# TensorE's pass loop written out in a two-layer graph attention kernel

**Profiler page.** How to read it: one execution, slowest core, us unless ns; L and a number is a source line. 1 busy time by engine, 2 the same in 40 slices (tenths; PEclk the granted TensorE clock), 3 DMA queues, 4 the chain that set the end, 5 groups by cost and what they waited for, 6 DMA issues and landing times.

```text
span 1139.3 us, 33303 instructions
## 1 busy us (share of the span) xinstructions
PE 1068.5 (94%) x13096; PEld 921.7 (81%) x13096; DVE 928.9 (82%) x1834; ACT 825.5 (72%) x691; POOL 1.6 (0%) x8
## 2 busy tenths in 40 slices
PE   6979898999989898989999999998998998999996
PEld 2439898999989898989654449998998998999442
DVE  3867999899999999998688147997897898878676
ACT  1259999989898989898144249887886888694451
POOL 0000000000000000000000000000000000000000
PEclk9989999999999899999999999999999999999999
DMA  8871111011110101110311012001000100000412
GB/s 344 335 276 39 41 39 40 39 40 40 39 40 26 38 17 40 39 41 2 121 65 75 37 42 73 20 20 40 20 20 22 34 25 21 20 20 18 132 56 91
DMA packets 21148, 70.97 MB, mean 62 GB/s; under 512 B 2848, under 2 KB 3744, under 8 KB 16384
## 3 DMA queue, kind: packets, MB, share of 16 engines
q1 hardware_dynamic: 20992, 68.66, 16.4%
HBM read 60.07 MB, written 8.59 MB: 60 GB/s over the span
## 4 chain that ended last, share of the span: by engine, by line
PE 68%; DVE 15%; issue 7%; ACT 5%; DMA 2%; DVEq 1%; ACTq 0%; SPq 0%; POOL 0%
PE psum L1049 38%; PE psum L1041 8%; PE psum L1012 6%; DVE arena L738 5%; ACT steps L451 5%; PE psum L1118 4%; PE psum L1045 4%; PE psum L1182 2%; PE psum L1159 2%; DVE num L760 2%; PE psum L1083 2%; DVE step_v L710 2%; DVE arena L750 1%; DMA arena<-adjT 1%; DMA feat<-xT 1%
## 5 line engine op out<-in xcount | busy, mean ns | idle before, releaser
L451 ACT ACTIVATE steps<-arena,thr_unit 128x1024 uint8<-128x1024 f32 (+1 forms) x464 | 669.3, 1517 | 16.8 <-DVE arena L738 15.0
L1049 PE MATMUL psum<-arena 128*128 128x100 bf16 (+1 forms) x9216 | 643.2, 227 | 15.4 <-DVE arena L750 7.1
L1049 PEld LDWEIGHTS psum<-arena 128*128 128x128 fp8e4 x9216 | 607.1, 98 | 18.3 <-issue 17.0
L738 DVE SCALAR_TENSOR_TENSOR arena<-steps,near 128x256 uint32<-128x256 uint32 (+1 forms) x464 | 247.2, 538 | 41.2 <-ACT steps L451 31.8
L1041 PE MATMUL psum<-arena 128*128 128x200 bf16 x1536 | 242.2, 252 | 30.6 <-issue 17.0
L1045 PE MATMUL psum<-arena,near 128*128 128x100 bf16 x1536 | 228.5, 210 | 0.0
L1041 PEld LDWEIGHTS psum<-arena 128*128 128x128 fp8e4 x1536 | 152.2, 99 | 33.0 <-issue 32.5
L750 DVE TENSOR_SCALAR arena<-arena 128x256 uint32<-128x256 uint32 (+1 forms) x416 | 142.0, 341 | 31.8 <-DVE arena L738 21.8
L1045 PEld LDWEIGHTS psum<-arena,near 128*128 128x128 fp8e4 x1536 | 151.6, 99 | 0.2 <-issue 0.2
L760 DVE TENSOR_REDUCE num<-psum 128x132 f32<-128x396 f32 (+1 forms) x256 | 131.9, 562 | 23.9 <-PE psum L1045 11.1
L1012 PE MATMUL psum<-w_proj,feat 128*128 128x512 f32 x256 | 115.4, 606 | 11.5 <-DMA feat<-xT 11.0
(11 more groups left out here) (76 smaller groups left out, 515.8 us busy)
## 6 DMA issues: line engine op xcount, KB each, us to landing
arena<-adjT SPq DMA_DIRECT2D x16, 1024.0 KB, 10.6
arena<-rows SPq DMA_DIRECT2D x16, 1024.0 KB, 4.7
arena<-rows SPq DMA_DIRECT2D x16, 512.0 KB, 3.7
feat<-xT SPq DMA_DIRECT2D x4, 1024.0 KB, 11.6
arena<-x SPq DMA_DIRECT2D x16, 256.0 KB, 2.7
x_keep<-arena SPq DMA_DIRECT2D x16, 256.0 KB, 2.0
arena<-x_keep SPq DMA_DIRECT2D x16, 256.0 KB, 2.7
out<-arena SPq DMA_DIRECT2D x16, 256.0 KB, 2.1
```

What stands on the lines that cost most here:

```text
L451: nc.scalar.activation(steps[:, lay.step_slot[use], 0:lay.W], row(lay, s % 2), ACT.Identity, bias=thr_unit[:, s % 2, 0, t:t + 1], scale=BIG)\
L738: nc.vector.scalar_tensor_tensor(out=masks(lay, slot, 0).bitcast(u32), in0=src.bitcast(u32), scalar=SIGNS, in1=near(lay, s, t).bitcast(u32 ...
L1049: last = nc.tensor.matmul(bank_out(lay, it, m, m + 1), masks(lay, t % MASK_SLOTS, m)[:, at], src[:, m, :], start=(first and m == 0), stop= ...
```

**Starting point.**

| | before |
|---|---|
| median of three runs | 1142.35 us (1142.1 to 1143.58) |
| the profiled execution's own time | 1141.09 us |
| span in the profile | 1139.3 us, 33303 instructions |
| TensorE matmul, weight load busy | 1068.5 us (94%), 921.7 us (81%) |
| VectorE, ScalarE busy | 928.9 us (82%), 825.5 us (72%) |
| matmuls of the attention stages, L1041, L1045, L1049 | 1536 + 1536 + 9216 |
| share of the chain of waits: TensorE, VectorE, "issue", ScalarE | 68%, 15%, 7%, 5% |
| instruction queue q8 | 126 packets, 2.06 MB, 0.8% of 16 engines |

**Reference program.**

```python
def attention_layer(x, adj, W, a1, a2):        # per head
    seq = x @ W                                # 2048 x d
    s = leaky_relu((seq @ a1)[:, None] + (seq @ a2)[None, :], 0.2)
    p = softmax(where(adj > 0, s, -inf))       # 2048 x 2048
    return p @ seq

x = layernorm(x + elu(concat_heads(attention_layer(x, ...)) @ W_out + b_out))
e = elu(concat_heads(attention_layer(x, ...)))
x = layernorm(x + mlp(e))                      # 512 -> 256 -> 128 -> 256 -> 512
```

**Modification.** Only the line that opens TensorE's loop changes. The body is then emitted for each pass: eight times in the first layer and four in the second, with constants as the semaphore targets instead of register values. The instructions of a pass, their order and their waits stay. ScalarE, VectorE and SyncE keep their loops.

```diff
             def attention(lay):
@@ -1052,7 +1052,7 @@
-                with pe.Fori(0, lay.Q, 1) as q:
+                for q in range(lay.Q):
                     for s in range(SB):
 
                         pe.wait_ge(S[n, "lo_made"], SB * q + (lay.UH * (s // lay.UH) + FIRST_SHARES))
```

**Outcome.** Faster: a run takes 2.6% less time than it did.

| | before | after |
|---|---|---|
| median | 1142.96 us (1142.1 to 1144.69, 4 runs) | 1113.07 us (1112.65 to 1113.52, 4 runs) |
| span of the profiled execution, instructions | 1139.3 us, 33303 | 1111.0 us, 32613 |
| mean granted clock of TensorE | 0.978 | 0.994 |
| instruction queue q8 | 126 packets, 2.06 MB | 105 packets, 1.72 MB |

The ratio of the times is 0.9744, with a 95% interval of 0.9729 to 0.976: 29.9 us less. The forecast was 1112 us.

The account below looks back on a forecast made before the run. TensorE was taken to set the pace in both attention stages. Savings of 17 us in the first layer and 13 in the second make 30, so 1142.35 - 30 = 1112 us, in 1098 to 1127.

Parts of the forecast that it names:

- The idle time was the price of the jump: TensorE at pass boundaries of both attention stages: the weight load's 3.58 us on "issue" comes from jumping back in the loop.
- 35 us of idle time: Ten boundaries in both layers: removing the jumps takes away 24.3 us in the first and 10.7 us in the second.
- A stream without gaps: Both attention stages: TensorE may keep the higher clock, worth up to 2.4 us a pass in the first, about 1 in the second.
- The pass at 1.00: First layer: a pass at granted clock 1.00 needed 54.15 us busy, against 56.59 at 0.95 after a gap.
- the 2.4 us a pass: First layer: the most that keeping the higher granted clock may be worth in each pass.
- the first layer's gap of 3.47 us: First layer, each of seven boundaries: idle 3.47 us; with the clock, 2.4 us arrives at each, 17 us together.
- 4.3 were to arrive at each of three boundaries: Second layer, where TensorE leads: gap and clock, less some waiting for masks, give 4.3 us each, 13 us together.
- Code volume: TensorE's written-out passes: no new cost, since each pass of 2048 instructions seems to be fetched afresh already.
- The slower outcome feared: TensorE's body is kept near the engine and a straight stream of 24,000 instructions stalls in fetching; about 1190 us, chance 0.03.
- the two stalls a pass: Straight TensorE stream: fetch stalls of about a gap's length twice in each of 12 passes, 3.5 us each, 84 us.
- The match given for it: Instruction queue before the change: 2.06 MB matches 33303 executed instructions of some 62 bytes, so passes seem fetched afresh.

**Why the prediction was right.**

The main cause of the 29.9 us: at each of ten pass boundaries TensorE's loop jumped back to the head of a body of more than 2048 instructions, TensorE stood still for 3.1 to 3.7 us, in which a packet of the instruction queue landed, and behind nine of the ten it then ran 3 to 6 us at a granted clock of 0.50. Written out, TensorE runs on across the boundaries, at a clock of 1.00. That it is the far jump is shown by two runs. With two passes in a turn of the loop, and register values in every wait as before, gaps stood at the four boundaries that still had a jump and the time was 1122.5 us, 2.0% less than the kernel before where the change gave 2.6%. With the passes written out and a jump of a few instructions at each boundary it was 1115.3 us, with gaps of about 0.3 in the first layer. That the standing still is enough for the whole loss, slow clock included, is shown by a third: an idle time of about 3 us made at the ten places by a short loop of eight turns, without a far jump, brought back the old time, 1143.9 us against 1143.8. (The first layer lost 4.0 us more than before there, the second 3.0 less.)

That code is fetched at a far jump is read from the instruction queue q8: 126 packets with ten far jumps, 116 with four, 105 with none, and 105 also in the four kernels with short loops, the longest of which executes 970 instructions more than the kernel after. So 2.1 packets go with each far jump of the kernel before, 2.75 with each of the four, and none with a near one. Their times place the stall. Below are two windows, each over a gap of TensorE. The first is of the kernel before, 314.0 to 317.4 us, where TensorE stops at 314.1 and starts at 317.58: all DMA traffic in GB/s, in 40 slices by the start of a packet, and the packets of q8. The second, 199.9 to 203.4 us, is a gap made by the loop of eight turns, with the packets of all queues:

```profile
GB/s 193 0 0 0 0 0 0 0 0 0 0 0 0 0 0 0 0 0 0 0 0 0 0 0 0 0 0 0 0 0 0 0 0 0 0 0 0 0 0 0
q8 instruction: 1, 0.02, 2.3%
```

```profile
DMA packets 0, 0.00 MB, mean 0 GB/s; under 512 B 0, under 2 KB 0, under 8 KB 0
```

At each of the ten far jumps of the kernel before, a packet of q8 lands 0.9 to 1.6 us after the stop, TensorE starts again 2.1 to 2.3 us after that landing, and the next packet begins only then (at most 0.12 us before the first matmul). With two passes in a turn it was 2.1 to 2.5 us at four jumps. The branches have records of their own, here those of the kernel before and those of the loops of eight turns (ns shortest/median/longest, first and last start in us):

```profile
L1055 PEldq COMPARE_BRANCH  x12: 83/3592/4526, 137.0 to 1049.7; - x12
```

```profile
L1057 PEldq COMPARE_BRANCH  x80: 76/208/237, 140.2 to 965.5; - x80
```

The ten branches taken to the far head last 3.3 to 4.5 us, the two that leave the loop 0.08, and the near ones 0.24 at most. In each of the ten a packet of q8 lands, of 16384 bytes as all of them, and the branch ends 1.3 to 1.5 us after the last such landing; the first matmul starts 0.8 us after its end. What fills the 1.3 to 1.5 us, and how the instructions after a jump come to TensorE, the trace does not show.

Point by point:

- The idle time was the price of the jump, since the weight load waited for nothing that the profile shows and the drains and masks came earlier. Right at nine of the ten; at the second layer's middle boundary a drain would have held TensorE for 1.67 of the 3.50 us anyway. TensorE's own record named a mask or a drain as releaser ("3.37 <-DVE arena L750"), and that was only the last event before it started: with the jump gone, TensorE runs on there.
- 35 us of idle time would go. Nearly: the seven gaps of the first layer went (23.2 us), and of 10.6 us in the second 1.7 stayed at the middle boundary and 0.4 for masks. But 17.5 us of idle time came back inside the first layer's passes, as short waits for masks.
- A stream without gaps would keep the higher clock. Right: 0.97 and 0.98 before, 1.00 and 1.00 after. In the second layer it is worth 1.6 us for each gap (88.89 us for a pass behind a gap of 2.95, 87.26 behind one of 1.83, both made by short loops), where about 1 was put. The pass at 1.00 with which the first layer's passes were compared was no pass without a gap: it began behind one of 3.07 us, after which the clock happened to hold. And the 2.4 us a pass belong to the two passes that ran slowly for some 6 us; the four others that lost the clock ran slowly for 3.0 to 3.4.
- Of the first layer's gap of 3.47 us and its clock 2.4 were to arrive at each boundary, 17 us in all. It was 15.2, or 2.2 each, a little less. The 2.4 did not follow from the rows given for it, which had VectorE waiting 1.6 us a pass at the drains; that it came so near is partly luck. These waits went from 11.1 us to 2.2 in all. After the change VectorE is busy 54.19 us and ScalarE 53.56 of a pass of 56.90, they wait for each other too (in two passes, 288.0 to 401.8 us, ScalarE 6.7 us for VectorE's products and VectorE 3.9 for ScalarE's steps), and TensorE waits for their masks. Which of the two now sets the pace was not tested.
- In the second layer 4.3 were to arrive at each of three boundaries, 13 us. It was 12.7.
- Code volume would cost nothing, as each pass was fetched afresh already. Right in effect: in the straight stream TensorE waited for masks and one drain alone, and less was fetched than before. The slower outcome feared, a body kept near the engine and stalls twice in each pass of a straight stream, showed nowhere; the two stalls a pass were the author's estimate. The match given for it, 2.06 MB for 33303 instructions of some 62 bytes, was a coincidence: after the change it is 1.72 MB for 32613, 53 bytes. The 1.72 MB fit TensorE's own instructions, of which the trace after has 26954: 64 bytes each, an estimate from these two counts. At 64 bytes the 27644 before make 1.77 MB, so by this estimate 0.29 MB, 29 KB for each of ten jumps, were fetched beyond what was executed.

The view that carried the sum is two passes of the first layer side by side, each over about one period (us, then PE, PEld, DVE, ACT, POOL busy, PEclk, DMA); before, then after:

```profile
292.70:351.50 58.80, 55.36 (x1028) 55.09 (x1026) 55.00 (x93) 53.65 (x31) 0.00 (x0) 0.97 0.11 38
```

```profile
344.90:401.80 56.90, 54.38 (x1027) 53.80 (x1024) 54.19 (x93) 53.56 (x31) 0.00 (x0) 1.00 0.11 39
```

VectorE and ScalarE had 3.8 and 5.2 us of slack in a pass of 58.80 us. A boundary of the first layer could not give more than that, and gave 2.2 of VectorE's 3.8; the engines also wait for each other (in two passes of the kernel before, 292.7 to 411.3 us, ScalarE 10.3 us and VectorE 3.9). So the gaps and the clock together, 3.3 us and over 1 us at a boundary, could not all arrive in the first layer, while the second, where VectorE and ScalarE were busy 85% and 81% of the stage, passed nearly all of it on.

**What to carry to other kernels.**

Where the pacing engine sits idle once in each turn of its loop, at the head of the body, with "issue" in front of the weight load, suspect the jump, even if the matmul behind it names a producer. Look whether a packet of the instruction queue lands in that gap. Price it as gap (here 3.1 to 3.7 us) plus the slow restart behind it (1.6 us in the second layer), times the turns less one, and cut that down to the slack of the next engine in that stage and to any other wait at the same place. Two passes in a turn gave about three quarters of the gain here (2.0% of 2.6%) for twice the code instead of four and eight times. The loops of ScalarE, VectorE and SyncE stayed; what they cost was not tested.

**What the runs showed of the hardware that was not expected.**

A turn of a loop of three instructions on TensorE (the records L1057: EVENT_SEMAPHORE 51 ns, ALU_OP 36, COMPARE_BRANCH 208) took 0.52 us: with 32 turns the increments start 864.2 to 880.4 us, 31 turns apart. The gaps go with it: in the first layer 0.29 to 0.41 us with two turns, 2.40 to 2.55 with six, 3.42 to 3.58 with eight and 15.96 to 16.11 with 32. So in the first layer eight turns stopped TensorE about as long as the far jump of the kernel before, 3.07 to 3.56 us.

The stop at a far jump ended a nearly fixed time after a packet of the instruction queue had landed, 2.1 to 2.3 us at the ten jumps of the kernel before and 2.1 to 2.5 at the four with two passes in a turn.

Whether the clock fell behind a gap was not settled by the length of the gap alone. In the kernel with six turns it held behind a gap of 2.40 us that ended at 199.82, and fell behind the first layer's six others of 2.42 to 2.55, here the one that ended at 256.41:

```profile
256.40:257.40 1.00, 0.99 (x11) 0.97 (x12) 1.00 (x2) 1.00 (x2) 0.00 (x0) 0.50 0.00 0
257.40:258.40 1.00, 1.00 (x14) 0.96 (x12) 1.00 (x3) 1.00 (x1) 0.00 (x0) 0.50 0.00 0
258.40:259.40 1.00, 1.00 (x15) 0.96 (x13) 1.00 (x2) 1.00 (x2) 0.00 (x0) 0.55 0.00 0
```

In the kernel before it held over the whole pass that began behind a gap of 3.07 us at 141.13, and with two passes in a turn behind one of 2.66 in the second layer. What else decides it stays open.
